# First RWKV block: value weights centred from four buffers in other gaps, and the gate weight product taken apart on TensorE

## The chip, the cores and the metric

The kernel runs on the 8 cores of one Trainium2 chip, each core on one batch row of 4096 tokens x 1024 channels; the cores exchange nothing. The metric is the device time of the slowest core in microseconds (us). Each core has TensorE (PE, with its weight loads PEld), VectorE (DVE), ScalarE (ACT), GpSimd (POOL) and SyncE (SP), which only issues DMAs here. POOL issues DMAs as well, on a queue of its own.

## The reference, cut to what matters

Four residual sub-layers run one after the other: attention, a slot FFN, an RWKV block, the FFN again. The change lies in the first work of the RWKV block:

```
xv = x + xx * (maa_v + mv);  xg = x + xx * (maa_g + mg)
v = xv @ Wv
g = tanh(xg @ gate_w1) @ gate_w2
y = wkv6(r, k, v, wdec, u)
mu = y.mean(-1); var = y.var(-1)            # per head of 64
yn = (y - mu) / sqrt(var + 0.00064) * ln_g + ln_b
out = (yn * g) @ Wo
```

The mean over a head is linear in `v`, so the kernel takes it out of `Wv` ahead of time: each group of 64 columns of `Wv` is centred ("centred value weights"), row tile by row tile. The bias part of the norm is folded as well: `(gate_w2 * ln_b) @ Wo`, a 64 x 1024 matrix `gwo`, is computed once at the start of the block ("the gate weight product").

## The kernel before, in words

The RWKV sub-layer is `emit_attn_b`. It walks over 32 tiles of 128 tokens in 16 blocks of 256 (`n`); a block has two chunks of 128 (`c`). All work is named by tokens such as `("MX", n, pr, s)`, and `around(n, eng)` lists by hand, for each engine, in which order the tokens of a block stand. Each engine executes its list in order and waits on semaphores (`Ev`). What matters here, in block 0:

- `P2` adds the result of the FFN to a tile of x; `LS`, `LR`, `LN` are the layer norm (DVE, POOL, ACT); `LT` transposes it; `XX` is the token shift difference (POOL), `XA` its product with `maa_x` (ACT), `XXX` their sum (DVE), `LA` the low-rank projection of it (PE, then ACT).
- `MX n,pr,s` is the data-dependent mix: PE makes a PSUM tile, DVE multiplies by xx (L2423), POOL adds x (L1948). `pr` 0 is for decay and key, `pr` 1 for value and receptance, `pr` 2 for the gate. Two PSUM pairs `bB` and two SBUF tiles `b_m` alternate.
- `DW`, `K n,o2`, `R n,o2`, `V n,c,h` are projections on PE (L2021, L2035, L2045), each into one of two banks `bF` which ACT empties. `PW n,o2` is the decay: PE, an exponential on ACT (L2286), a cumulative sum on DVE (L2444), which frees the bank.
- `MU q`, DVE, scales keys and receptances of chunk q (from L2458 on), and PE's `KT`, `W`, `V` and `Y` of that chunk follow it.
- `centre(dc)`, DVE: a `reduce_sum` over each head (L2349) and one `scalar_tensor_tensor` (L2351) from a 128 x 1024 f32 tile of `bWv`, which SP loaded (L2690), to `Wv[:, dc]`. There are eight. Two f32 buffers, `xr[0]` and `xr[1]`, alternate. Two calls of `centre` stand ahead of each of DVE's `MX 0,1,s`.
- At `GATE`, which is `MX 0,1,3`: PE transposes the 64 x 1024 product of gate weights and bias (L2164), DVE copies it (L2525), and PE multiplies it by `Wo` in two halves of 8 matmuls (L2171) through one PSUM bank, each half cast by DVE into `gwo` (L2530) before PE goes on.
- SP, in order: two small tables, three 64 x 1024 loads for the gate weights, stores of x tiles 0 and 1, loads of x tiles 2 and 3 (L2662), the eight `bWv` loads, then a wait for the last `centre` and the loads and stores that follow. POOL's queue carries, from before the block, large weight loads, then the block's own small weights (L2546).

Of the kernel before, what the change touches and what calls it, by code (L numbers as in the profile page):

```python
# [280 lines left out]
def build(nc, sh):  # L281
# [1356 lines left out]
    def emit_attn_b(x_in, x_mid, x_out, bw_pre, nx):  # L1638
# [251 lines left out]
               for i, (k, n) in enumerate(wparts.items())}  # L1890
        e_w.update({k: bw_pre[k] for k in "kro"})
        e_w["sm"] = Ev(ctx, "wld0", range(2), 16)
        e_wv = [Ev(ctx, f"wld{i + 1}", range(i, 8, 2), 16) for i in range(2)]
        e_cv = Ev(ctx, "b_cv", range(8))
        e_cvm = Ev(ctx, "b_cvm", range(8))
        e_ini = Ev(ctx, "b_ini", ["dve"])
# [57 lines left out]
                mm[:].rearrange("p (o q) -> p o q", o=4),  # L1954
                hf[n % 2][:, 4 * s:4 * s + 4, :], ALU.add)

        GATE = ("MX", 0, 1, 3)

        def pe(t):
            for tok in order["pe"]:  # L1960
# [114 lines left out]
                elif k == "W":  # L2075
                    q, hh = tok[1], tok[2]
                    c = q % 2
                    psW = p_free(t, tok)
                    if hh == 0:
                        d_["MU"].wait_ge(t, ("MU", q))  # L2080
                        a_["RB"].wait_ge(t, ("RB", q))
                    for j in range(4):
                        hp = 4 * hh + j
                        for par in range(2):
                            r0 = 64 * par
                            mm = t.matmul(psW[:, par, j * 128:(j + 1) * 128],  # L2086
                                          kbase[r0:r0 + 64, hp, c, :],
                                          rbase[r0:r0 + 64, hp, c, :],
                                          start=True, stop=True,
                                          skip_group_check=True)  # L2090
                elif k == "E":
                    ps = f_free(t, tok)
                    q = tok[1]
                    c = q % 2
                    a_["KT"].wait_ge(t, ("KT", q))
                    for h in range(NH):
                        r0 = 64 * (h % 2)
                        mm = t.matmul(ps[r0:r0 + 64, (h // 2) * 64:(h // 2 + 1) * 64],
                                      kht[:, h * 64:(h + 1) * 64],
                                      vt[(q // 2) % 2][:, c, h * 64:(h + 1) * 64],  # L2100
                                      start=True, stop=True,
                                      skip_group_check=True)
                elif k == "Y":
                    q = tok[1]
                    c = q % 2
                    if q > 0:
                        d_["YN"].wait_ge(t, ("YN", q - 1))
                        a_["SB"].wait_ge(t, ("SB", q))
                    g_["DV"].wait_ge(t, ("DV", q))
                    d_["W"].wait_ge(t, ("W", q, 1))  # L2110
                    for par in range(2):
                        t.matmul(psY[:, par, :], identb[:],
                                 dv[:, par * 512:(par + 1) * 512],
                                 start=True, stop=False, skip_group_check=True)
                    for h in range(NH):
                        hp, par = h // 2, h % 2
                        t.matmul(psY[:, par, hp * 64:(hp + 1) * 64],
                                 Pb[:, hp // 4, par, hp % 4, :],
                                 vt[(q // 2) % 2][:, c, h * 64:(h + 1) * 64],
                                 start=False, stop=False, skip_group_check=True)  # L2120
                    for h in range(NH):
                        hp, par = h // 2, h % 2
                        r0 = 64 * par
                        mm = t.matmul(psY[:, par, hp * 64:(hp + 1) * 64],  # L2124
                                      rbase[r0:r0 + 64, hp, c, :],
                                      S_b[r0:r0 + 64, hp, :],
                                      start=False, stop=True,
                                      skip_group_check=True)
                elif k == "G":
                    ps = f_free(t, tok)  # L2130
                    q, par = tok[1], tok[2]
                    c = q % 2
                    a_["GW"].wait_ge(t, ("GW", q // 2))
                    gview = gd2[:].rearrange("p (a b j) -> p a b j", b=2, j=64)
                    mm = t.matmul(ps[:], gin[(q // 2) % 2][:, c * 128:(c + 1) * 128],
                                  gview[:, :, par, :], start=True, stop=True)
                elif k == "YT":
                    ps = f_free(t, tok)
                    d_["G"].wait_ge(t, ("G", tok[1], 1))
                    pst = ps[:].bitcast(BF16)  # L2140
                    for dc in range(NDC):
                        mm = t.transpose(pst[:, dc * 128:(dc + 1) * 128],
                                         yg[:, dc * 128:(dc + 1) * 128], identb[:])
                else:
                    ps = f_free(t, tok)
                    q, h = tok[1], tok[2]
                    c = q % 2
                    if h == 0:
                        a_["YT"].wait_ge(t, ("YT", q))
                    for dc in range(NDC):  # L2150
                        t.matmul(ps[:], ygT[:, dc, c * 128:(c + 1) * 128],  # L2151
                                 Wo[:, dc, h * 512:(h + 1) * 512],
                                 start=(dc == 0), stop=False)
                    mm = t.matmul(ps[:], gin[(q // 2) % 2][:, c * 128:(c + 1) * 128],  # L2154
                                  gwo[:, h * 512:(h + 1) * 512],
                                  start=False, stop=True)
                p_[k].inc(mm, tok)
                if tok == GATE:

                    e_g2m.wait_ge(t, "mul")  # L2160
                    e_w["o"].wait_ge(t, 0)
                    pst = psY[:, 0, :].bitcast(BF16)
                    for dc in range(NDC):
                        mm = t.transpose(pst[:, dc * 64:(dc + 1) * 64],  # L2164
                                         yg[0:64, dc * 128:(dc + 1) * 128],
                                         identb[0:64, 0:64])
                    e_g2p.inc(mm, "tp")
                    e_g2v.wait_ge(t, "ev")
                    for h in range(2):
                        for dc in range(NDC):  # L2170
                            mm = t.matmul(psY[0:64, 1, :],  # L2171
                                          dv[:, dc * 64:(dc + 1) * 64],
                                          Wo[:, dc, h * 512:(h + 1) * 512],
                                          start=(dc == 0), stop=(dc == NDC - 1))
                        e_g2p.inc(mm, f"mm{h}")
                        e_g2v.wait_ge(t, f"cp{h}")

        def act(a):
            e_w["sm"].wait_ge(a, 1)
            for tok in order["act"]:  # L2180
                k = tok[0]
                if tok == ("LA", 0):
# [20 lines left out]
                elif k == "XA":  # L2203
                    n = tok[1]
                    g_["XX"].wait_ge(a, ("XX", n))
                    if n > 0:
                        p_["R"].wait_ge(a, ("R", n - 1, 3))
                    for oc in range(NDC):
# [130 lines left out]
        def dve(v):  # L2339
            ysv = ysq.rearrange("p (a b j) -> p a b j", a=2, j=64)  # L2340

            def centre(dc):

                x = xr[dc % 2]
                e_wv[dc % 2].wait_ge(v, dc)
                if dc > 0:
                    e_cv.wait_ge(v, dc - 1)
                x3 = x.rearrange("p (h j) -> p h j", j=64)
# [6 lines left out]

            for tok in order["dve"]:
                k = tok[0]
                if k == "MX" and tok[1] == 0 and tok[2] == 1:
                    centre(2 * tok[3])
                    centre(2 * tok[3] + 1)  # L2360
                if tok == ("XXX", 0):
                    v.memset(lr[32:64, :], 1.0)
                    v.memset(lr[64:97, :], 1.0)
# [17 lines left out]
                    v.tensor_tensor(gw2, ysq[0:64, :], xr[0][0:64, :], ALU.mult)  # L2381
                    e_g2m.inc(v.tensor_tensor(yg[0:64, :], ysq[0:64, :],
                                              xr[1][0:64, :], ALU.mult), "mul")
                if k not in dve_k:
                    continue
                if k == "P2":
# [136 lines left out]
                if tok == GATE:  # L2523
# [1 line left out]
                    e_g2v.inc(v.tensor_copy(dv[:, 0:512],  # L2525
                                           psY[:, 0, :].bitcast(BF16)[:, 0:512]),
                             "ev")
                    for h in range(2):
                        e_g2p.wait_ge(v, f"mm{h}")
                        e_g2v.inc(v.tensor_copy(gwo[0:64, h * 512:(h + 1) * 512],  # L2530
                                               psY[0:64, 1, :]), f"cp{h}")

        def pool(gp):
            gp.memset(mhalf[:], -0.5)
# [114 lines left out]
        def sp(s_):  # L2649
# [31 lines left out]
            e_lg.inc(s_.dma_start(out=xr[1][0:64, :], in_=dram["blnb"][:, :]), 2)  # L2681
            for g in range(2):
                st2(g)
            for g in range(2):
                ldx(g + 2)
            e_g2m.wait_ge(s_, "mul")
            for dc in range(8):
                if dc >= 2:
                    e_cv.wait_ge(s_, dc - 2)
                e_wv[dc % 2].inc(s_.dma_start(  # L2690
                    out=xr[dc % 2], in_=dram["bWv"][dc * 128:(dc + 1) * 128, :]), dc)
            e_cv.wait_ge(s_, 7)
            ldr(0)
            ldr(1)
# [57 lines left out]
```

## Time and profile before

| | before |
|---|---|
| median of 3 runs | 2113.41 us (2112.73 to 2114.83) |
| profiled execution, its own time | 2113.81 us |
| span of its slowest core (core 6) | 2112.3 us |
| spans of the other cores | 2103.4 to 2109.7 us |
| mean granted clock, core 6 | 0.882 of full |
| busy in the span: PE, DVE, ACT, POOL | 79%, 65%, 51%, 42% |
| chain that ended last: PE, DVE, issue, ACT, POOL | 54%, 17%, 12%, 8%, 5% |

The chain that ended last is followed back from the last instruction. "Issue" is time in which an engine waited for nothing that the profile shows. The RWKV sub-layer starts at 764.3 us in core 6's span.

### The profile page before, as it was taken

How to read it: one execution, taken by the hardware profiler on the slowest of the kernel's cores; microseconds unless marked ns; L12 is line 12 of the kernel's file. 1: busy time of each engine (PE TensorE's matmuls, PEld its weight loads, DVE VectorE, ACT ScalarE, POOL GpSimd, SP SyncE). 2: the span in 40 equal slices, each digit the busy share in tenths (PEclk: the TensorE clock that was granted, in tenths of full speed). 3: DMA queues.
4: the chain of work that ended last, by engine and by line, in shares of the span. 5: the costliest groups of instructions: out<-in, count | busy, mean ns of one | idle time of the engine just before them, and what ended most of it. 6: DMA issues, size and time to landing. Idle time of an engine off the chain costs nothing.

```text
span 2112.3 us, 43090 instructions; the slowest of 8 cores (2103.4 to 2112.3 us)
## 1 busy us (share of the span) xinstructions
PE 1661.7 (79%) x14611; PEld 957.9 (45%) x14790; DVE 1374.5 (65%) x2325; ACT 1071.5 (51%) x1707; POOL 879.0 (42%) x748
## 2 busy tenths in 40 slices
PE   5999999998878634788777887887877878767756
PEld 2445455454434322455444555444544545534431
DVE  5466757565367547576776767777677766657747
ACT  0267585766455411565445654556645556426520
POOL 3011111110032123666676766767667766643200
PEclk9999999999889855899989998889988889879965
DMA  9636656466299993011211211111112111059679
GB/s 186 120 86 133 149 127 164 116 151 153 91 208 283 257 195 116 31 61 61 71 57 55 81 61 71 61 67 64 71 71 71 51 61 58 24 159 331 200 259 333
DMA packets 94328, 262.15 MB, mean 124 GB/s; under 512 B 12897, under 2 KB 29282, under 8 KB 93732
## 3 DMA queue, kind: packets, MB, share of 16 engines
q1 hardware_dynamic: 52404, 176.89, 24.5%
q0 software_dynamic: 37104, 65.72, 17.6%
q10 hardware_dynamic: 4608, 16.78, 2.2%
q8 instruction: 126, 2.06, 0.4%
q14 instruction: 86, 0.70, 0.1%
HBM read 232.00 MB, written 80.48 MB: 148 GB/s over the span
## 4 chain that ended last, share of the span: by engine, by line
PE 54%; DVE 17%; issue 12%; ACT 8%; POOL 5%; DMA 3%; DVEq 1%; ACTq 0%; POOLq 0%; SPq 0%
PE bF L2035 11%; PE aF L496 6%; PE bF L2151 6%; PE aF L537 5%; PE bF L2045 4%; PE aS L569 3%; PE aO L552 3%; ACT Wslot L606 3%; POOL xout L1948 2%; ACT hfeat L2272 2%; DVE b_kbase L2459 1%; PE aF L504 1%; POOL htok L2623 1%; DVE b_m L2423 1%; ACT b_vt L2279 1%
## 5 line engine op out<-in xcount | busy, mean ns | idle before, releaser
L606 ACT ACTIVATE Wslot<-aS,cvals_s 128x1024 bf16<-128x1024 f32 (+1 forms) x352 | 301.3, 909 | 127.5 <-PE aS L569 127.0
L1948 POOL TENSOR_TENSOR xout<-b_m,b_hf 128x1024 bf16<-128x1024 bf16 x128 | 249.6, 1967 | 94.0 <-DVE b_m L2423 93.8
L2035 PE MATMUL bF<-xout,Wslot 128*128 128x256 bf16 x2048 | 246.6, 276 | 32.3 <-ACT hfeat L2272 19.3
L2035 PEld LDWEIGHTS bF<-xout,Wslot 128*128 128x128 bf16 x2048 | 195.1, 99 | 68.2 <-issue 43.7
L2423 DVE TENSOR_TENSOR b_m<-bB,b_xx 128x1024 bf16<-128x1024 f32 x128 | 152.6, 1211 | 2.4 <-POOL xout L1948 1.7
L2151 PE MATMUL bF<-Wslot,b_ygT 128*128 128x512 bf16 x479 | 131.7, 423 | 16.1 <-issue 7.4
L2272 ACT ACTIVATE hfeat<-bF 128x512 bf16<-128x512 f32 x128 | 76.2, 595 | 131.1 <-PE bF L2035 131.1
L569 PE MATMUL aS<-aQf,aKf 64*128 64x512 bf16 (+3 forms) x768 | 118.3, 337 | 18.9 <-ACT Wslot L606 12.2
L537 PE MATMUL aF<-Wslot,aOf 128*128 128x512 bf16 x481 | 119.4, 392 | 6.3 <-issue 3.0
L2045 PE MATMUL bF<-Wslot,xout 128*128 128x512 bf16 x481 | 118.9, 385 | 4.7 <-ACT hfeat L2272 1.6
L804 POOL TENSOR_SCALAR ave<-amv 128x1 f32<-128x1 f32 x36 | 9.2, 255 | 258.6 <-DVE amv L622 258.6
L552 PE MATMUL aO<-aVaug,Wslot 128*128 128x65 bf16 x2144 | 106.9, 197 | 7.2 <-DVE Wslot L689 6.9
L2612 POOL TENSOR_TENSOR b_rk<-hfeat 128x1024 bf16<-128x1024 bf16 x32 | 68.9, 2153 | 100.9 <-ACT hfeat L2272 100.7
L2328 ACT ACTIVATE xout<-bY 128x1024 f32<-128x1024 f32 x32 | 32.5, 1015 | 147.6 <-PE bY L2124 147.6
L552 PEld LDWEIGHTS aO<-aVaug,Wslot 128*128 128x128 bf16 x2144 | 86.8, 99 | 42.1 <-issue 21.9
L2444 DVE TENSOR_TENSOR_SCAN b_cib<-b_m,bF 128x512 f32<-128x512 bf16 x64 | 78.2, 1221 | 40.5 <-ACT bF L2286 40.3
L2642 POOL TENSOR_TENSOR b_rstd<-b_gv,b_mhalf 128x16 f32<-128x16 f32 x32 | 97.5, 3047 | 4.7
L2479 DVE TENSOR_TENSOR b_Pb<-bB,maskB_s 128x1024 bf16<-128x1024 f32 x64 | 78.1, 1220 | 30.6 <-PE bB L2086 30.4
L2392 DVE TENSOR_TENSOR xin<-bF,xin 128x512 f32<-128x512 f32 x64 | 44.1, 691 | 81.5 <-PE bF L1975 71.9
L676 DVE TENSOR_TENSOR xout<-aF,xout 128x512 f32<-128x512 f32 x64 | 44.1, 690 | 73.3 <-PE aF L537 68.1
L2521 DVE TENSOR_TENSOR xin<-bF,xin 128x512 f32<-128x512 f32 x64 | 44.2, 691 | 66.9 <-PE bF L2154 65.0
L2151 PEld LDWEIGHTS bF<-Wslot,b_ygT 128*128 128x128 bf16 x512 | 51.4, 107 | 77.0 <-issue 37.0
(363 smaller groups left out, 3793.5 us busy)
## 6 DMA issues: line engine op xcount, KB each, us to landing
xin<-x1d SPq DMA_DIRECT2D x64, 512.0 KB, 6.3
xin<-x SPq DMA_DIRECT2D x32, 512.0 KB, 6.7
xout<-x SPq DMA_DIRECT2D x32, 512.0 KB, 6.1
x1d<-xout SPq DMA_DIRECT2D x32, 512.0 KB, 3.8
x2d<-xin SPq DMA_DIRECT2D x32, 512.0 KB, 2.8
xin<-x2d SPq DMA_DIRECT2D x32, 512.0 KB, 3.3
x3d<-xin SPq DMA_DIRECT2D x32, 512.0 KB, 2.6
xin<-x3d SPq DMA_DIRECT2D x30, 512.0 KB, 9.0
```

The source lines that it names most:

```text
L496: mm = t.matmul(ps[:], w[:, dc, o * 128:(o + 1) * 128], hf[b % 2][:, dc, :], start=(dc == 0), stop=(dc == NDC - 1))
L537: mm = t.matmul(ps[:], Of[:, dc, tt * 128:(tt + 1) * 128], Wo[:, dc, h * 512:(h + 1) * 512], start=(dc == 0), stop=(dc == NDC - 1))
L552: mm = t.matmul(psO[par][:, qt * 65:qt * 65 + 65], prob(g)[:, kt, par * 512 + qt * 128: par * 512 + (qt + 1) * 128], Vaug[:, kt, 2 * p + p ...
L569: mm = t.matmul(psS[i % 2][:, par, 0:512 - qo], Kf[64 * par:64 * par + 64, p, k * 128:(k + 1) * 128], Qf[b % 2][64 * par:64 * par + 64, p, ...
L606: e_ex.inc(a.activation(Pk[:, :, qo:512], psS[i % 2][:, :, 0:512 - qo], AF.Exp, bias=cvals[:, 1:2], scale=0.125), s)
L1948: return eng.tensor_tensor(dst, mm[:].rearrange("p (a o q) -> p a o q", a=2, o=2), hf[n % 2][:, 2 * s:2 * s + 2, :].unsqueeze(1).broadcast_to(
L2035: mm = t.matmul(ps[:, o * 256:(o + 1) * 256], w[:, dc, oc * 128:(oc + 1) * 128], mixb[:, sl, dc, :], start=(dc == 0), stop=(dc == NDC - 1))
L2045: mm = t.matmul(ps[:], mixb[:, 0, dc, c * 128:(c + 1) * 128], Wv[:, dc, h * 512:(h + 1) * 512], start=(dc == 0), stop=(dc == NDC - 1))
L2151: t.matmul(ps[:], ygT[:, dc, c * 128:(c + 1) * 128], Wo[:, dc, h * 512:(h + 1) * 512], start=(dc == 0), stop=False)
L2272: ins = a.activation(dst[:, 2 * o2:2 * o2 + 2, :], bank(tok)[:].rearrange("p (a q) -> p a q", q=256), AF.Identity)
L2423: ins = v.tensor_tensor(m4, src.rearrange("p (a q) -> p a q", a=2), xx[:, 2 * s:2 * s + 2, :].rearrange("p a q -> p (a q)").unsqueeze(1).b ...
L2642: ins = gp.tensor_tensor(rstd[:], gv[:], mhalf[:, 0:1].broadcast_to([128, 16]), ALU.pow)
```

## The change

Three edits, all in the start of the RWKV sub-layer.

1. `bWv` tiles have four buffers: `xout[:, 1]`, `xout[:, 2]` (which `mixb` takes over from the first `MX` on), `xr[0]`, `xr[1]`. SP issues tiles 0 and 1 directly after the two stores, ahead of the loads of x tiles 2 and 3; then tiles 2 and 3; a tile dc >= 4 waits for `centre(dc - 4)`. DVE runs `centre` 0 to 3 ahead of `XXX 0`, 4 and 5 ahead of `MX 0,0,0`, 6 ahead of `PW 0,0`, 7 ahead of `PW 0,1`.
2. The gate weight product: the transposes and DVE's copy are at `MX 0,0,3`; PE's 16 matmuls by `Wo` are at `MX 0,2,0`, into two banks, with no wait between the halves; DVE's two casts are ahead of `MU 0`; PE's `Y 0` waits for them.
3. ACT's wait for the small tables (`sm`) is put from the start of its program to `XA 0`, which reads `maax`.

```diff
 e_w["sm"] = Ev(ctx, "wld0", range(2), 16)
-e_wv = [Ev(ctx, f"wld{i + 1}", range(i, 8, 2), 16) for i in range(2)]
+e_wv = [Ev(ctx, f"b_wv{i}", range(i, 8, 4), 16) for i in range(4)]
+wvs = [xout[:, 1, :], xout[:, 2, :], xr[0], xr[1]]
 e_cv = Ev(ctx, "b_cv", range(8))
...
-GATE = ("MX", 0, 1, 3)
+GATE, GATE2 = ("MX", 0, 0, 3), ("MX", 0, 2, 0)
...
                 a_["SB"].wait_ge(t, ("SB", q))
+            else:
+                e_g2v.wait_ge(t, "cp1")
             g_["DV"].wait_ge(t, ("DV", q))
...
             e_g2m.wait_ge(t, "mul")
-            e_w["o"].wait_ge(t, 0)
             pst = psY[:, 0, :].bitcast(BF16)
...
             e_g2p.inc(mm, "tp")
+        elif tok == GATE2:
             e_g2v.wait_ge(t, "ev")
+            e_w["o"].wait_ge(t, 0)
             for h in range(2):
                 for dc in range(NDC):
-                    mm = t.matmul(psY[0:64, 1, :],
+                    mm = t.matmul(psY[0:64, 1 - h, :],
                                   dv[:, dc * 64:(dc + 1) * 64],
...
                 e_g2p.inc(mm, f"mm{h}")
-                e_g2v.wait_ge(t, f"cp{h}")
 def act(a):
-    e_w["sm"].wait_ge(a, 1)
     for tok in order["act"]:
...
             g_["XX"].wait_ge(a, ("XX", n))
+            if n == 0:
+                e_w["sm"].wait_ge(a, 1)
             if n > 0:
...
-        x = xr[dc % 2]
-        e_wv[dc % 2].wait_ge(v, dc)
+        x = wvs[dc % 4]
+        e_wv[dc % 4].wait_ge(v, dc)
         if dc > 0:
...
         k = tok[0]
-        if k == "MX" and tok[1] == 0 and tok[2] == 1:
-            centre(2 * tok[3])
-            centre(2 * tok[3] + 1)
+        if tok == ("MX", 0, 0, 0):
+            centre(4)
+            centre(5)
+        elif tok in (("PW", 0, 0), ("PW", 0, 1)):
+            centre(6 + tok[2])
+        if tok == ("MU", 0):
+            for h in range(2):
+                e_g2p.wait_ge(v, f"mm{h}")
+                e_g2v.inc(v.tensor_copy(gwo[0:64, h * 512:(h + 1) * 512],
+                                       psY[0:64, 1 - h, :]), f"cp{h}")
         if tok == ("XXX", 0):
...
                                       xr[1][0:64, :], ALU.mult), "mul")
+            for dc in range(4):
+                centre(dc)
         if k not in dve_k:
...
                      "ev")
-            for h in range(2):
-                e_g2p.wait_ge(v, f"mm{h}")
-                e_g2v.inc(v.tensor_copy(gwo[0:64, h * 512:(h + 1) * 512],
-                                       psY[0:64, 1, :]), f"cp{h}")
...
         st2(g)
-    for g in range(2):
-        ldx(g + 2)
-    e_g2m.wait_ge(s_, "mul")
     for dc in range(8):
-        if dc >= 2:
-            e_cv.wait_ge(s_, dc - 2)
-        e_wv[dc % 2].inc(s_.dma_start(
-            out=xr[dc % 2], in_=dram["bWv"][dc * 128:(dc + 1) * 128, :]), dc)
+        if dc == 2:
+            for g in range(2):
+                ldx(g + 2)
+            e_g2m.wait_ge(s_, "mul")
+        if dc >= 4:
+            e_cv.wait_ge(s_, dc - 4)
+        e_wv[dc % 4].inc(s_.dma_start(
+            out=wvs[dc % 4], in_=dram["bWv"][dc * 128:(dc + 1) * 128, :]), dc)
     e_cv.wait_ge(s_, 7)
```

VectorE, from the gate weights' two products (64x1024) on; L2409 and L2422 are `XXX 0`, L2392 and L2405 are `P2`, the `b_gn` and `Wslot` pairs are `centre`, the first `b_m` is `MX 0,0,0`. Before:

```order
L2382 TENSOR_TENSOR htok<-xout,xin 64x1024
L2409 TENSOR_TENSOR xout<-xout,b_hf0 128x2048
L2392 TENSOR_TENSOR xin<-bF1,xin 128x512
L2392 TENSOR_TENSOR xin<-bF0,xin 128x512
...
L2423 TENSOR_TENSOR b_m0<-bB0,b_xx 128x1024
L2423 TENSOR_TENSOR b_m1<-bB1,b_xx 128x1024
```

and now, where one pair stands for two in each place (four `centre` ahead of `XXX 0`, two behind `P2`):

```order
L2393 TENSOR_TENSOR htok<-xout,xin 64x1024
L2353 TENSOR_REDUCE b_gn<-xout 128x16
L2355 SCALAR_TENSOR_TENSOR Wslot0<-b_gn,xout 128x1024
...
L2422 TENSOR_TENSOR xout<-xout,b_hf0 128x2048
L2405 TENSOR_TENSOR xin<-bF1,xin 128x512
...
L2353 TENSOR_REDUCE b_gn<-xout 128x16
L2355 SCALAR_TENSOR_TENSOR Wslot0<-b_gn,xout 128x1024
...
L2436 TENSOR_TENSOR b_m0<-bB0,b_xx 128x1024
```

Four centrings have come ahead of `XXX 0`, and two between `P2` and the first mix.

TensorE, from `MX 0,1,2` (the first row) to `R 0,0` (the last); L2035 and L2036 are `K 0,2`, then `K 0,3`, then `R 0,0`. Before:

```order
L2000 MATMUL bB<-b_lr,b_mw2B 128x256 x4
L2035 MATMUL bF<-xout,Wslot 128x256 x16
L2057 MATMUL bF<-b_din,b_gd 128x256 x2
L2000 MATMUL bB<-b_lr,b_mw2B 128x256 x4
L2164 MATMUL bY<-identb_s,htok 128x64 x8
L2171 MATMUL bY<-Wslot,htok 64x512 x16
L2035 MATMUL bF<-xout,Wslot 128x256 x16
L2057 MATMUL bF<-b_din,b_gd 128x256 x2
L2008 MATMUL bB<-b_lrC,b_mw2C 128x256 x4
L1969 MATMUL bF<-identb_s,htok 128x128 x8
L2008 MATMUL bB<-b_lrC,b_mw2C 128x256 x4
L2057 MATMUL bF<-b_din,b_gd 128x256 x2
```

and now:

```order
L2001 MATMUL bB<-b_lr,b_mw2B 128x256 x4
L2036 MATMUL bF<-xout,Wslot 128x256 x16
L2058 MATMUL bF<-b_din,b_gd 128x256 x2
L2001 MATMUL bB<-b_lr,b_mw2B 128x256 x4
L2036 MATMUL bF<-xout,Wslot 128x256 x16
L2058 MATMUL bF<-b_din,b_gd 128x256 x2
L2009 MATMUL bB<-b_lrC,b_mw2C 128x256 x4
L2175 MATMUL bY<-Wslot,htok 64x512 x16
L1970 MATMUL bF<-identb_s,htok 128x128 x8
L2009 MATMUL bB<-b_lrC,b_mw2C 128x256 x4
L2058 MATMUL bF<-b_din,b_gd 128x256 x2
L2036 MATMUL bF<-xout,Wslot 128x256 x16
```

The 16 matmuls by `Wo` have gone from ahead of `K 0,3` to behind `PW 0,2` and `MX 0,2,0`, and the transposes have left the piece for a place in front of it.

SyncE's DMA issues, from the two stores of x tiles on. Now:

```order
L2676 DMA x2d<-xin 128x1024 x2
L2700 DMA xout<-bWv 128x1024 x2
L2671 DMA xin<-x1d 128x1024 x2
L2700 DMA xin<-bWv 128x1024 x2
L2700 DMA xout<-bWv 128x1024 x2
L2700 DMA xin<-bWv 128x1024 x2
L2683 DMA xin<-x2d 128x1024 x2
```

Before, all eight `bWv` loads stood behind the loads from `x1d`; two are now ahead of them.

## Rows read from the trace of the kernel before

**Rows 1.** The page: the span of the slowest core.

```profile
span 2112.3 us, 43090 instructions; the slowest of 8 cores (2103.4 to 2112.3 us)
```

**Rows 2.** Windows, core 6: busy us (x instructions) by engine, PEclk, DMA share, GB/s.

```profile
788.37:808.40 20.03, 7.39 (x40) 3.45 (x41) 12.65 (x14) 1.55 (x3) 8.78 (x7) 0.59 0.28 70
808.40:822.20 13.80, 8.35 (x50) 5.25 (x51) 13.17 (x14) 2.39 (x5) 4.71 (x5) 0.75 0.44 146
822.20:845.26 23.06, 12.14 (x46) 5.72 (x47) 14.50 (x14) 2.45 (x4) 4.82 (x3) 0.50 0.49 165
845.26:851.88 6.62, 5.66 (x36) 3.58 (x37) 1.22 (x1) 2.33 (x4) 0.00 (x0) 0.76 0.01 2
```

**Rows 3.** Waits of PE (808 to 846) and DVE (779 to 852): us, times, longest.

```profile
PE bY L2171 <- DVE htok L2525: 8.9, 1, 8.9
PE bF L2035 <- DVE b_cib L2444: 5.5, 1, 5.5
...
DVE xout L2409 <- ACT xout L2209: 9.1, 1, 9.1
```

**Rows 4.** Timeline of DVE: start, us, instruction, [idle before <- releaser].

```profile
788.37 1.23 DVE L2409 TENSOR_TENSOR xout<-xout,b_hf 128x2048 bf16<-128x2048 bf16 x1 [9.12 <-ACT xout L2209]
...
799.17 2.34 DVE L2423 TENSOR_TENSOR b_m<-bB,b_xx 128x1024 bf16<-128x1024 f32 x2
...
806.94 2.40 DVE L2351 SCALAR_TENSOR_TENSOR Wslot<-b_gn,xin 128x1024 bf16<-128x1024 f32 x1
...
814.59 1.22 DVE L2349 TENSOR_REDUCE b_gn<-xin 128x16 f32<-128x1024 f32 x1
...
819.71 1.21 DVE L2423 TENSOR_TENSOR b_m<-bB,b_xx 128x1024 bf16<-128x1024 f32 x1
820.84 1.21 DVE L2444 TENSOR_TENSOR_SCAN b_cib<-b_m,bF 128x512 f32<-128x512 bf16 x1
...
839.80 0.68 DVE L2530 CAST b_gwo<-bY 64x512 bf16<-64x512 f32 x1 [3.84 <-PE bY L2171]
...
866.52 0.85 DVE L2458 TENSOR_TENSOR b_khf<-hfeat,b_res 128x1024 bf16<-128x1024 bf16 x1
```

**Rows 5.** Timeline of PE.

```profile
813.61 0.61 PE L2000 MATMUL bB<-b_lr,b_mw2B 33*128 33x256 bf16 x4
...
822.20 3.57 PE L2035 MATMUL bF<-xout,Wslot 128*128 128x256 bf16 x16 [5.45 <-DVE b_cib L2444]
...
857.48 1.89 PE L2045 MATMUL bF<-Wslot,xout 128*128 128x512 bf16 x8 [0.73 <-ACT hfeat L2272]
```

**Rows 6.** Timelines of ACT and POOL.

```profile
772.84 1.28 ACT L2229 ACT_TABLE_LOAD   x1 [28.57 <-DMA b_td<-btd]
...
825.87 0.60 ACT L2272 ACTIVATE hfeat<-bF 128x512 bf16<-128x512 f32 x1 [8.75 <-PE bF L2035]
...
800.53 7.72 POOL L1948 TENSOR_TENSOR xout<-b_m,b_hf 128x1024 bf16<-128x1024 bf16 x4 [0.92 <-DVE b_m L2423]
```

**Rows 7.** Timeline of SP: start and length of DMA issues.

```profile
767.21 1.27 SPq L2667 DMA_DIRECT2D x2d<-xin  x2
...
780.40 47.18 SPq L2690 DMA_DIRECT2D xin<-bWv  x8
...
841.99 14.07 SPq L2662 DMA_DIRECT2D xin<-x1d  x2
```

**Rows 8.** DMA issues from 767.7, 780.35 and 841: KB, us from issue to landing.

```profile
x2d<-xin SPq DMA_DIRECT2D x2, 512.0 KB, 11.7
...
xin<-bWv SPq DMA_DIRECT2D x1, 512.0 KB, 13.9
...
xin<-x1d SPq DMA_DIRECT2D x1, 512.0 KB, 3.4
```

**Rows 9.** DMA queues between 773 and 777: packets, MB, share of 16 engines.

```profile
q1 hardware_dynamic: 292, 1.02, 82.8%
q0 software_dynamic: 302, 0.15, 27.9%
```

## The prediction, as put on record before the run

> **What bounds the kernel now.** I read the page first: the slowest core's span is 2112.3 us [rows 1], and its profiled execution took 2113.81 us, 1.5 us around the span and 0.4 above the median of the three runs shown. The chain that ended last changes engine all the time, so a us saved counts only where that chain stands at that moment. The change lies between about 764 and 870 us, so I cut that piece into windows whose ends are instructions that TensorE and VectorE must reach in order. They run from the start of `XXX 0` (788.37) to the first `DW` matmul (808.40), to `K 0,2` (822.20), to `K 0,3` (845.26), to `R 0,0` (851.88) [rows 2]. What lies behind `R 0,0` is a steady pattern of 16 blocks that this change touches in one place only, so I let a shift of `R 0,0` pass to the end of the kernel one for one.
>
> In the second and third window VectorE is busy 13.17 of 13.80 us and 14.50 of 23.06; TensorE is busy 8.35 and 12.14, at a granted clock of 0.75 and 0.50 (half is the 1.2 GHz level) [rows 2]. The waits name who holds TensorE: 8.9 us for VectorE's copy at L2525, which stands behind all eight centrings, and 5.5 for the cumulative sum L2444 [rows 3]. Ahead of that, VectorE itself stands still for 9.1 us before `XXX 0`, waiting for ScalarE's `XA` [rows 3, 4]. So the start of the block is bound by the centrings from 805 to 835 and then by the gate product, while a gap lies open at 779.25 to 788.37.
>
> **The change part by part.** One centring is a reduce and a `scalar_tensor_tensor`; two of them took 819.71 - 814.59 = 5.1 us [rows 4], so 2.55 us each.
>
> *Four centrings ahead of `XXX 0`.* VectorE is free at 788.37 - 9.12 = 779.25 [rows 4]. If the tiles were there, four centrings would end at 779.25 + 10.3 = 789.6, 1.2 us later than `XXX 0` starts now. But tiles 2 and 3 are asked for only behind the loads of x tiles 2 and 3: SP's `bWv` issues begin at 780.40 [rows 7], which the change does not move forward for them, because the loads of x ahead of them wait for the stores of x to land. The first of them landed 13.9 us after its issue [rows 8], at 794.3. So what decides is how fast SP's queue drains. The row: between 773 and 777 both queues had work, and SP's queue (q1) moved 1.02 MB in 4 us, 292 packets beside 302 of POOL's queue (q0) [rows 9]. The packets went about one for one, and SP's are larger, so it got most of the bytes. At 0.255 MB/us a tile of 0.52 MB takes 2.06 us. The stores are issued at 767.21 and some 0.65 later [rows 7] and the second lands 11.7 us after its issue [rows 8], at 779.6. Tiles 0 and 1 now stand in the queue directly behind them, at work from then on, then x 2 and 3, then tile 2, the fifth: 779.6 + 5 x 2.06 = 789.9, and tile 3 at 792.0. `centre(2)` starts at 790.0, `centre(3)` ends at 795.1, and `XXX 0` starts there, **6.7 us later** than now. Bounds: 1.2 below, and above 14.5, by the first rival.
>
> The Trainium skill, DMA: Bandwidth & Descriptors, section Queues, rings and completion order, says that each DMA engine goes round between the queue rows that have work, packet by packet. The one-for-one count above agrees with it. By it q1 keeps its pace while q0 works through small packets, which is the 6.7; by a plain sharing of time the tiles would come later, which is the first rival.
>
> *Cover.* What these transfers push back is q0's load of the small weights. The first mix needs them, but VectorE reaches it only at 795.1 + 10.8 + 5.1 = 811.0. I cost this at nothing; if they came after 811 it would cost us for us.
>
> *Two centrings ahead of `MX 0,0,0`.* `P2` and `MX 0,0,0` follow `XXX 0` now after 799.17 - 788.37 = 10.8 us [rows 4], of which TensorE's and ScalarE's `LA` are most. The centrings come behind that: **+5.1**, no cover.
>
> *First `DW` to `K 0,2`.* `K 0,2` waits for the cumulative sum `PW 0,0`, and starts 822.20 - 820.84 = 1.36 after it [rows 4, 5]. Now four centrings stand ahead of that sum, then one. `MX 0,1,1`'s matmuls come 813.61 - 808.40 = 5.2 after `DW` and take 0.6 [rows 5], the multiply ends at 7.1, the reduce at 8.3. The `scalar_tensor_tensor` then meets POOL's add of the same mix. Four such adds take 7.72 us, 1.9 each [rows 6], so this one runs from 7.3 to 9.2. The one centring that overlapped such an add had its `scalar_tensor_tensor` at 806.94 take 2.40, not some 1.2, and it ended (809.3) about 1.1 after the adds did (800.53 + 7.72 = 808.25) [rows 4, 6]. So I let it end at 9.2 + 1.1 = 10.3, and `K 0,2` start at 11.7: 13.8 - 11.7 = **-2.1**. Without the overlap it would be -2.8.
>
> The Trainium skill, SBUF — State Buffer, section SBUF: two separate sides, says that a VectorE instruction with two SBUF inputs and a GpSimd one that reads SBUF exclude each other for a whole instruction. The 2.40 agrees. It speaks against the new places, since `centre(6)` and `centre(7)` start right behind a mix; by the rule the sum is what stands here, without it 0.7 us less.
>
> *`K 0,2` to `K 0,3`.* Now 23.06 us [rows 2]: four centrings, two mixes, the copy, two times 8 matmuls and two casts of 0.68 [rows 4]. Afterwards `K 0,3` waits only until ScalarE has emptied `K 0,2`'s bank: 825.87 + 0.60 - 822.20 = 4.3, with 0.1 for the step 4.4 [rows 5, 6]. **-18.7.** `centre(7)` runs beside it; `PW 0,1` is ready for `PW 0,2` about when `K 0,3` ends, so no wait takes its place.
>
> *`K 0,3` to `R 0,0`.* Now 6.62, with TensorE idle for 0.96 of it [rows 2]. The 16 matmuls of the gate product come in. They have as many columns as two `V` of 1.89 us [rows 5]: 3.8. The idle goes, since this work covers the wait for `PW 0,2`. TensorE has then been busy since `K 0,2`, so I let `K 0,3` run 0.6 shorter. 6.62 + 3.8 - 0.96 - 0.6 = 8.9: **+2.2**. At 1.2 GHz the same columns take 2 x 3.57 = 7.1 [rows 5].
>
> *Casts ahead of `MU 0`.* `MU 0` starts at 866.52, and `KT` and `W` on TensorE and POOL's `DV` follow from it [rows 4]; two casts of 0.68 are **+1.3**, between 0 and 1.4. What `Y 0` newly waits for is done by then.
>
> *The wait for the small tables.* ScalarE's first work starts at 772.84, held by the load of `b_td` [rows 6]; it could start some 2 us earlier, and `XA` with it. With `XXX 0` behind the centrings nothing waits for `XA`: 0. If the tiles came early it would take nothing off either, as VectorE is then busy until 789.6.
>
> Sum: 6.7 + 5.1 - 2.1 - 18.7 + 2.2 + 1.3 = **-5.5 us**. Against its own 2113.8 that is 2108.3; against the median, 2107.9.
>
> **The rivals.**
>
> - *The transfers share time, not packets.* Tile 2 takes the old place of tile 0 (landed 794.3 [rows 7, 8]) with two more transfers ahead of it, each 3.3 x 0.52 / 1.02 = 1.7 us of the 16 engines (3.3 is 82.8% of 4 us, for 1.02 MB [rows 9]). It lands at 797.7, `XXX 0` starts at 802.9, 14.5 late: 2115.7, within 0.2%. For it: both queues are full until past 790. Against it: the count of packets.
> - *Slower.* The same place, later: VectorE stands in front of tile 2 with `XXX 0` and everything else behind it. It becomes a loss of over 0.2% (4.2 us) when `XXX 0` is 16.4 us late, that is when tile 2 lands after 799.6, 19 us past its issue. If two more transfers cost 3.4 us each, what a load alone needed at 842 [rows 7, 8], it lands at 801.1, and the time is 2119.1. Against it: 3.4 contains a start-up that a full queue hides.
> - *The gate product at 1.2 GHz.* If the granted clock falls in the short idle before `K 0,2` and stays down, +3.3 for the 16 matmuls and +0.6 for `K 0,3`: 2111.8. For it: 0.50 through the whole third window [rows 2]; against it: TensorE no longer idles there.
> - *The tiles come early.* `XXX 0` only 1.2 late: 2102.4.
>
> The loads of x behind the last centring could also bind. The first was issued at 841.99 and landed 3.4 later [rows 7, 8], 6.5 before `R 0,0`; with `R 0,0` 6.8 us earlier and the last centring some 1.5 later it would have almost no slack. A gain beyond the forecast is likely cut there.
>
> **How the numbers follow.** Forecast 0.47, early tiles 0.10, shared time 0.20, slow gate product 0.13, slower 0.10. The forecast's own range is 2105 to 2111. The whole range takes in the early tiles at the lower end and most of shared time at the upper: 2102 to 2115. A difference of 0.2%, 4.2 us, is about what a measurement of this kernel can tell from none; the forecast lies only 1.3 us beyond it. Faster 0.54, same 0.35, slower 0.11.
>
> **What would show it.** In the changed profile, at core times like these: tile 2 landing near 790 and `XXX 0` starting near 795; 15.9 us from `XXX 0` to `MX 0,0,0`; 11.7 from `DW` to `K 0,2`, with `centre(6)`'s second instruction near 2 us; 4.4 from `K 0,2` to `K 0,3`; 16 gate matmuls in under 4 us behind it; `MU 0` directly behind two casts. The prediction is wrong if VectorE's wait for tile 2 reaches past 797, if a load of x holds `P2` after `R 0,0`, or if the shift of `R 0,0` is taken back in the blocks that follow.

## The result, and the profile after

| | before | changed | ratio, 95% interval |
|---|---|---|---|
| median, first measurement | 2114.12 us | 2122.55 us | 1.0038 (1.0027 to 1.0048) |
| median, second, beside other runs | 2116.0 us | 2122.22 us | 1.0022 (1.0012 to 1.0033) |

The change made the kernel 0.2 to 0.4% slower. The forecast was 2107.9 us against 2113.4, in a range of 2102 to 2115: wrong in sign. (Medians are over all runs of a kernel; a ratio leaves disturbed runs out.)

The page and the same cuts as in [rows 2], in the profiled execution of the changed kernel, whose slowest core is core 0, not 6:

```profile
span 2115.7 us, 43266 instructions; the slowest of 8 cores (2107.2 to 2115.7 us)
```

```profile
797.20:822.34 25.14, 7.73 (x48) 4.05 (x49) 17.24 (x21) 1.55 (x3) 8.78 (x7) 0.57 0.17 46
822.34:833.52 11.18, 8.00 (x50) 5.29 (x51) 6.10 (x7) 2.38 (x5) 4.87 (x5) 0.78 0.01 1
833.52:837.53 4.01, 4.00 (x23) 2.41 (x23) 3.91 (x3) 0.74 (x2) 1.92 (x1) 0.57 0.00 0
837.53:846.08 8.55, 7.82 (x54) 4.47 (x53) 3.67 (x4) 4.41 (x9) 2.12 (x1) 1.00 0.74 252
```

The four windows were forecast as 25.1, 11.7, 4.4 and 8.9 us; before they were 20.03, 13.80, 23.06 and 6.62. So from `XXX 0` to `R 0,0` the change does what was said, 63.5 us became 48.9. The loss lies ahead of this piece and behind it. Ahead, VectorE's timeline (start, us, instruction, idle before and releaser), against [rows 4]:

```profile
776.28 1.21 DVE L2393 TENSOR_TENSOR htok<-xout,xin 64x1024 bf16<-64x1024 f32 x1
781.69 1.22 DVE L2353 TENSOR_REDUCE b_gn<-xout 128x16 f32<-128x1024 f32 x1 [4.20 <-DMA xout<-bWv]
...
792.08 1.22 DVE L2353 TENSOR_REDUCE b_gn<-xin 128x16 f32<-128x1024 f32 x1 [5.17 <-DMA xin<-bWv]
...
797.20 1.22 DVE L2422 TENSOR_TENSOR xout<-xout,b_hf 128x2048 bf16<-128x2048 bf16 x1
```

VectorE stood 4.2 us for tile 0 and 5.2 for tile 2. Behind `R 0,0`, the casts, `MU 0`, and POOL's `XX 1` (L2596) beside it, then TensorE:

```profile
860.72 1.27 DVE L2370 CAST b_gwo<-bY 64x512 bf16<-64x512 f32 x2
861.91 0.67 DVE L2471 TENSOR_TENSOR b_khf<-hfeat,b_res 128x1024 bf16<-128x1024 bf16 x1
862.51 1.21 DVE L2472 SCALAR_TENSOR_TENSOR b_kbase<-b_res,hfeat 128x1024 bf16<-128x1024 bf16 x1
863.64 4.08 DVE L2474 TENSOR_TENSOR b_rbase<-hfeat,b_res 128x1016 bf16<-128x1016 bf16 x1
```

```profile
862.67 4.51 POOL L2596 TENSOR_TENSOR b_xx<-b_hf 128x2048 bf16<-128x2048 bf16 x1 [1.66 <-ACT b_hf L2203]
872.82 1.91 POOL L2632 TENSOR_TENSOR htok<-b_vt,b_dsb 128x1024 bf16<-128x1024 bf16 x1 [5.64 <-DVE b_dsb L2481]
```

```profile
867.87 0.82 PE L2066 MATMUL bF<-identb_s,b_khf 128*128 128x128 bf16 x8 [4.81 <-DVE b_rbase L2474]
...
869.16 3.05 PE L2046 MATMUL bF<-Wslot,xout 128*128 128x512 bf16 x8
```

The last product of `MU 0` took 4.08 us; before, the same instruction:

```profile
868.43 0.68 DVE L2461 TENSOR_TENSOR b_rbase<-hfeat,b_res 128x1016 bf16<-128x1016 bf16 x1
```

It ended at 867.72, 0.54 us behind POOL's subtraction (867.18), which is most of one run of its own (0.68); the distance is 0.54 us on all eight cores. TensorE idled 4.81 us for it, and the next `V` took 3.05 instead of 1.89 us. A window over that `V` has a granted clock of 0.59, where the one ahead of it had 1.00:

```profile
861.00:867.80 6.80, 2.06 (x14) 0.86 (x11) 6.72 (x5) 1.94 (x5) 4.52 (x2) 1.00 0.19 77
867.80:872.00 4.20, 4.13 (x24) 2.01 (x25) 1.23 (x1) 1.98 (x2) 0.00 (x0) 0.59 0.00 0
```

One core of one execution is a poor measure: the spans of the eight cores of one execution differ by 8 to 22 us, and the block starts within a spread of up to 14 us. So all runs are compared by this table, read from the timelines of all eight cores: us from the core's first `P2`, mean over the cores. The last column is the duration of that product, the same on all eight.

```
                     XXX 0  MX 0,0,0  first V  MU 0   KT 0   Y 0    XXX 1  XXX 15   product
before                22.3    33.1     90.1    99.1  101.8  107.5  108.7  1019.2     0.7
changed               33.6    49.5     88.0    98.2  104.2  111.6  112.7  1025.6     4.1
changed, again        34.3    50.1     88.4    98.6  104.5  112.3  113.5  1023.8     4.1
e1_casts_early        35.2    51.2     89.8    98.8  101.6  107.2  108.4  1020.5     0.7
e2_two_behind         22.7    45.1     83.5    93.7   99.6  107.4  108.5  1020.7     4.1
e3_gate_only          22.6    33.4     81.5    92.4   98.3  106.0  107.2  1019.3     4.1
e4_centre_only        34.7    50.7     97.6   106.6  109.4  115.0  116.2  1027.9     0.7
e5_gate_casts_early   21.7    32.5     81.0    91.5   94.2   99.8  101.1  1011.5     0.7
e7_and_sp             22.0    32.8     81.3    90.3   93.1   98.7  100.0  1010.5     0.7
e9_tiles_first        30.7    46.7     85.2    95.4  101.4  108.9  110.0  1021.9     4.1
e10_table_wait        21.3    32.0     80.5    89.5   92.3   97.9   99.1  1012.1     0.7
e11_two_early         22.3    33.2     74.9    83.9   86.7   92.2   93.5  1006.0     0.7
```

In the changed kernel `XXX 0` is 11.3 us late, the first `V` 2.1 us early, `KT 0` 2.4 late, `Y 0` 4.1 late.

### The profile page after: what moved, and what is told of

It reads as the page before. It is cut to its first block, busy times and chain, and to the rows that moved or that the text cites. A ratio compares the mean times of both kernels' runs of the same rounds, so it can differ in the third digit from the quotient of the medians.

```text
span 2115.7 us, 43266 instructions; the slowest of 8 cores (2107.2 to 2115.7 us)
## 1 busy us (share of the span) xinstructions
PE 1688.1 (80%) x14790; PEld 954.6 (45%) x14790; DVE 1378.9 (65%) x2325; ACT 1071.6 (51%) x1707; POOL 879.3 (42%) x748
## 3 DMA queue, kind: packets, MB, share of 16 engines
q8 instruction: 126, 2.06, 0.4%
## 4 chain that ended last, share of the span: by engine, by line
PE 53%; DVE 16%; issue 11%; ACT 7%; DMA 6%; POOL 5%; DVEq 1%; ACTq 0%; SPq 0%; another core or an unknown queue 0%; POOLq 0%
PE bF L2036 10%; PE bF L2154 6%; PE aF L496 6%; PE aF L537 5%; PE bF L2046 4%; PE aS L569 4%; PE aO L552 3%; ACT Wslot L606 2%; POOL xout L1949 2%; DMA Wslot<-fWihT_h 2%; DVE b_cib L2457 2%; DVE b_kbase L2472 2%; ACT hfeat L2276 2%; POOL htok L2632 1%; PE aF L504 1%
## 5 line engine op out<-in xcount | busy, mean ns | idle before, releaser
L2036 PE MATMUL bF<-xout,Wslot 128*128 128x256 bf16 x2048 | 245.5, 275 | 18.5 <-ACT hfeat L2276 8.3
L2036 PEld LDWEIGHTS bF<-xout,Wslot 128*128 128x128 bf16 x2048 | 194.6, 98 | 65.1 <-issue 41.2
L2154 PE MATMUL bF<-Wslot,b_ygT 128*128 128x512 bf16 x512 | 142.4, 429 | 8.2 <-ACT b_vt L2283 6.2
L2046 PE MATMUL bF<-Wslot,xout 128*128 128x512 bf16 x512 | 124.8, 388 | 2.4 <-ACT hfeat L2276 2.0
L552 PEld LDWEIGHTS aO<-aVaug,Wslot 128*128 128x128 bf16 x2144 | 87.1, 100 | 41.8 <-issue 21.3
L2405 DVE TENSOR_TENSOR xin<-bF,xin 128x512 f32<-128x512 f32 x64 | 44.0, 691 | 82.0 <-PE bF L1976 81.0
L676 DVE TENSOR_TENSOR xout<-aF,xout 128x512 f32<-128x512 f32 x64 | 44.1, 691 | 68.6 <-PE aF L537 63.5
```

The costliest lines, as they stand in the source:

```text
L552: mm = t.matmul(psO[par][:, qt * 65:qt * 65 + 65], prob(g)[:, kt, par * 512 + qt * 128: par * 512 + (qt + 1) * 128], Vaug[:, kt, 2 * p + p ...
L2036: mm = t.matmul(ps[:, o * 256:(o + 1) * 256], w[:, dc, oc * 128:(oc + 1) * 128], mixb[:, sl, dc, :], start=(dc == 0), stop=(dc == NDC - 1))
L2046: mm = t.matmul(ps[:], mixb[:, 0, dc, c * 128:(c + 1) * 128], Wv[:, dc, h * 512:(h + 1) * 512], start=(dc == 0), stop=(dc == NDC - 1))
L2154: t.matmul(ps[:], ygT[:, dc, c * 128:(c + 1) * 128], Wo[:, dc, h * 512:(h + 1) * 512], start=(dc == 0), stop=False)
```

## The experiments

**e1, the casts moved.** Edit to the changed kernel:

```diff
-if tok == ("MU", 0):
+if tok == ("P2", 5, 1):
```

> The changed kernel with the two casts ahead of P2 5,1, where VectorE idled for 4.4 us, not ahead of MU 0. Theory A (the casts push MU 0's last product under POOL's XX 1, and the two exclude each other: it took 4.08 us, not 0.68): MU 0 starts 1.3 earlier, the product takes 0.7 again, KT comes some 4.5 us earlier, and the time is 4 to 5 us below the changed kernel's, a ratio to before of 1.0015 to 1.002. Rival B (the product is long for another reason, as that the block now starts at another time): the casts' 1.3 us at most come back, ratio 1.003 or more.

Measured, as a ratio to the kernel before, here and below: 0.9995 (0.9969 to 1.0020). The product is back at 0.7 us:

```profile
862.32 1.27 DVE L2370 CAST b_gwo<-bY 64x512 bf16<-64x512 f32 x2
866.80 0.69 DVE L2405 TENSOR_TENSOR xin<-bF,xin 128x512 f32<-128x512 f32 x1 [3.21 <-PE bF L1976]
...
869.32 0.68 DVE L2474 TENSOR_TENSOR b_rbase<-hfeat,b_res 128x1016 bf16<-128x1016 bf16 x1
```

```profile
869.37 4.09 POOL L2596 TENSOR_TENSOR b_xx<-b_hf 128x2048 bf16<-128x2048 bf16 x1 [1.66 <-ACT b_hf L2203]
```

Here the product starts 0.05 us ahead of POOL's subtraction and is not held. `MU 0` to `KT 0` is 2.8 us again, not 6.0, and `XXX 1` comes 4.3 us earlier than in the changed kernel although this run's `XXX 0` was 1.6 later. Rival B is out and theory A holds as to what lengthens the product: the place of the casts. The whole time's interval is too wide to size it.

**e2, two of the four centrings behind `XXX 0`.**

```diff
-for dc in range(4):
+for dc in range(2):
     centre(dc)
...
+if tok == ("P2", 2, 0):
+    centre(2)
+    centre(3)
```

> The changed kernel with centring 2 and 3 behind XXX 0, ahead of P2 2,0, where VectorE idled for 4.2 us. Theory C (the wait for tile 2 in front of XXX 0 is the larger part of the loss): XXX 0 starts some 9 to 11 us earlier, the first mix some 8 earlier as the centrings do not quite fit into the idle time, and the time is about 8 us below the changed kernel's, a ratio to before near 1.000. Rival (the tiles themselves hold VectorE wherever they are read): under 4 us, ratio 1.002 or more.

Measured: 1.0015 (0.9988 to 1.0043). `XXX 0` came 10.9 us earlier, as expected, but the first mix only 4.4: VectorE now stands behind `XXX 0` for tiles 2 and 3, which land no earlier: 30.2 and 32.8 us after the first `P2` in the mean, against 28.3 and 30.5 in the changed kernel. At `XXX 1` 4.2 us are left of the 8 expected, which is nearer the rival (under 4) than the theory.

**e3, the gate product's move alone**, on the kernel before: the hunks of the change that concern `GATE`, `GATE2`, the casts and `Y 0`.

> The kernel before with the gate product taken apart as in the change and nothing else: the centrings, the two buffers and the table wait stay. Theory D (the gate product's move is worth what the forecast gave the whole of K 0,2 to K 0,3, and the centrings' new places are what lost it): K 0,3 starts 4 to 5 us after K 0,2, PW 0,2 is then held by the centrings, R 0,0 is 10 to 14 us earlier, 8 to 11 less at the end as the loads of x behind the last centring bind: ratio 0.995 to 0.997. With MU 0's product under XX 1 as in the changed kernel, some 4 less: 0.997 to 0.999. Rival (the centrings hold VectorE anyway until 834, and the gate matmuls come at 1.2 GHz): under 2 us, ratio 0.999 or more.

Measured: 1.0011 (0.9984 to 1.0038), above both of theory D's figures, and the size that the rival gave. But the rival's reason is out: on the slowest core `K 0,3` comes 4.5 us after `K 0,2`, the 16 gate matmuls take 3.64 us at a granted clock of 1.00, and in the mean the first `V` is 8.6 us earlier. The rest is lost behind it: 10.9 us to `MU 0`, not 9.0, and the product at 4.1. What is left at `XXX 1` is 1.5, and at `XXX 15` nothing.

**e4, the centrings' move alone** (and the table wait), on the changed kernel with the gate product as before.

> The changed kernel with the gate product as before, at MX 0,1,3 and with its waits: only the centrings, the buffers and the table wait are changed. Theory D: XXX 0 is 10 late, two centrings add 5 ahead of the first mix, and only 6 to 8 come back behind it: 7 to 9 us slower than before, ratio 1.0035 to 1.0045. Rival (the centrings' new places are neutral and the gate's move is what lost): ratio 1.000 to 1.002.

Measured: 1.0051 (1.0034 to 1.0068), `XXX 1` 7.5 us later than before. By itself the centrings' part of the change loses more than the whole change does (4.0 there), and the gate product's move, even with its casts at `MU 0`, takes 3.5 of it back; the rival is out.

**e5, e3 with the casts early** (the edit of e1).

> The kernel before with the gate product taken apart, and the two casts ahead of P2 5,1 instead of MU 0. Theory A with D: MU 0's last product takes 0.7 and not 4.1, KT comes 4 to 5 us earlier than with the gate's move alone, XXX 1 is 5 to 7 us earlier than before, and the ratio to before is 0.997 to 0.998. Rival: the kernel's end moves in steps, and what is gained at XXX 1 is lost by XXX 15: ratio 0.999 or more.

Measured: 0.9960 (0.9946 to 0.9973). `XXX 1` is 7.6 us earlier than before, somewhat more than expected, and `XXX 15` 7.7, so the rival is out. e3 and this run differ in the place of the casts alone, which is worth 6.1 us at `XXX 1` here. A new wait shows on its slowest core:

```profile
845.64 0.69 DVE L2399 TENSOR_TENSOR xin<-bF,xin 128x512 f32<-128x512 f32 x1 [7.09 <-DMA xin<-x1d]
```

**e7, e5 with SP's order changed.**

```diff
 for dc in range(8):
     if dc >= 2:
         e_cv.wait_ge(s_, dc - 2)
+    if dc == 7:
+        st2(2)
+        st2(3)
...
+ldx(4)
 e_cv.wait_ge(s_, 7)
```

> The run before this one, with SP storing x tiles 2 and 3 ahead of the last value tile's load and loading x tile 4 ahead of its wait for the last centring. Theory E (with the gate product gone, the loads of x behind the last centring hold P2 4 and P2 5): MU 0 follows the first V after 9.1 us as before and not after 10.9, so 2 us less than the run before this one, ratio 0.996 to 0.997. Rival (only the order of the loads changes, and nothing waits for them): no difference.

Measured: 0.9957 (0.9942 to 0.9972). The first `V` to `MU 0` is 9.0 us as before, not 10.5 as in e5, and `XXX 1` 1.1 us earlier. The place of the wait is shown; its worth in the whole time is below what the two ratios can separate.

**e8, the changed kernel again.**

> The changed kernel itself, in more runs beside the kernel before. In the profiled executions the start of block 1 (XXX 1, counted from the first P2 of the block) is 4.0 us later in the mean over the cores, and XXX 15 is 6.4 later. If that is the whole of the change, the ratio is 1.002 to 1.004 here as well. Rival: the first measurement was drawn high by other things than the change, and the ratio is 1.001 or less.

Measured: 1.0022 (1.0012 to 1.0033), `XXX 1` 4.8 us late. The loss stands; its size lies between the two measurements.

**e9, value tiles 2 and 3 ahead of x tiles 2 and 3**, on the changed kernel (one run).

```diff
 if dc == 2:
+    e_g2m.wait_ge(s_, "mul")
+if dc == 4:
     for g in range(2):
         ldx(g + 2)
-    e_g2m.wait_ge(s_, "mul")
```

> The changed kernel with value tiles 2 and 3 ahead of x tiles 2 and 3 in SP's queue. Theory F (a tile's place in the queue sets when it lands, some 3 us a place): tile 2 is third and not fifth, XXX 0 starts 4 to 6 us earlier, near 28.5 after the first P2 against 33.6 in the mean. Rival (what holds tile 2 is its late issue and POOL's queue, not the two loads ahead): under 2 us earlier.

Measured: `XXX 0` at 30.7, so 2.9 us earlier than in the changed kernel's first profile and 3.6 than in its second. That lies between theory and rival. Tile 2 was issued 13.8 us after the first `P2` and landed at 25.2, in the changed kernel at 14.5 and 28.3 (means over the cores): two places in the queue, with the issue 0.7 us earlier, are worth some 3 us.

**e10, e7 with the table wait at `XA 0`.**

> The gate product apart, its casts early and SP's order (the run before), and now ScalarE's wait for the small tables at XA 0. With no centring ahead of XXX 0, ScalarE's chain holds it, so the wait counts: XXX 0 2 us earlier than 22.0 after the first P2, and 2 us less at XXX 1, ratio to before about 0.995. Rival (the 2 us are lost to a weight load or to P2 of the next tiles): ratio as without it, 0.996.

Measured: 0.9950 (0.9930 to 0.9970). `XXX 0` moved by 0.7 us in the mean, to 21.3 on seven cores and 21.4 on the eighth; the 2 us were not there to win. In the kernel before it had been 21.3 on three cores already: on these three ScalarE's first instruction waits for a layer-norm term from POOL, on the other five for the load of `b_td`. In e10 POOL's term is what is left. In the kernel before, that instruction starts 8.0 us after the first `P2` on core 6 [rows 6] and 5.8 on core 2:

```profile
763.42 1.28 ACT L2229 ACT_TABLE_LOAD   x1 [26.32 <-POOL b_nm L2575]
```

**e11, e10 with centrings 0 and 1 ahead of `XXX 0`**, from `xout[:, 1]` and `xout[:, 2]`; the other six use `xr` and stand at `MX 0,1,s`. SP loads tiles 0 and 1 ahead of x tiles 2 and 3, as in the changed kernel.

```diff
+for dc in ((2, 3), (4, 5), (6,), (7,))[tok[3]]:
+    centre(dc)
...
+centre(0)
+centre(1)
```

> As the run beside it, with centring 0 and 1 ahead of XXX 0, from the two buffers that the early tiles can have, and the other six at MX 0,1,s (two, two, one, one). Theory G (the early place is good for the two tiles that land in time): tiles 0 and 1 are centred 15 to 22 us after the first P2, XXX 0 starts 1 to 2 us later than beside it, the first V some 4 earlier, and the ratio is 0.993 to 0.994. Rival (tile 1 lands too late, and XXX 0 loses what is gained behind it): ratio 0.995 or more.

Measured: 2101.86 against 2116.2 us, 0.9933 (0.9919 to 0.9946), the fastest kernel of the study. On its slowest core:

```profile
779.02 1.22 DVE L2355 TENSOR_REDUCE b_gn<-xout 128x16 f32<-128x1024 f32 x1 [4.70 <-DMA xout<-bWv]
...
784.15 1.22 DVE L2422 TENSOR_TENSOR xout<-xout,b_hf 128x2048 bf16<-128x2048 bf16 x1
```

`XXX 0` is 1.0 us later than in e10, the first `V` 5.6 earlier. Theory G holds: the gap ahead of `XXX 0` was real, but it fits two tiles.

## Why the prediction was wrong

1. *Four centrings ahead of `XXX 0`: +6.7 forecast, +11.3 measured* in the mean (10.8 on core 6, from which the rows came). The step that failed is the landing of tile 2. It was forecast at 789.9, 25.0 us after core 6's first `P2`; it came at 28.3 in the mean over the cores. (1.2 us more come from core 6 itself: its old `XXX 0` stood at 23.5, not at the mean of 22.3, see e10.) I divided bytes by the rate of one 4-us window. In such a window on core 0, 782 to 786, the rate is there again, with an equal count of packets as in [rows 9]:

```profile
q1 hardware_dynamic: 291, 1.07, 80.4%
q0 software_dynamic: 308, 0.10, 24.4%
```

   But it does not hold over the stretch. On core 1, from the landing of the second store to that of tile 2 (775.1 to 789.3), q1 moved 0.18 MB/us, not 0.255, and q0 had two packets for each of q1's:

```profile
q1 hardware_dynamic: 710, 2.58, 54.5%
q0 software_dynamic: 1409, 0.83, 47.6%
```

   On core 0 the second store was down at 777.3, and between 777 and 779.5 q1 moved only 0.34 MB, 0.14 MB/us:

```profile
q1 hardware_dynamic: 93, 0.34, 56.0%
```

   Then tiles 0 and 1, the two x tiles and tile 2 landed at 781.6, 783.3, 786.4, 788.6 and 791.9, from tile 0 on some 2.6 us apart and not 2.06. The issues with their time to landing, of tile 0 and of tile 2:

```profile
xout<-bWv SPq DMA_DIRECT2D x1, 512.0 KB, 13.8
...
xin<-bWv SPq DMA_DIRECT2D x1, 512.0 KB, 14.0
```

   Between 778 and 792 q1 moved 3.4 MB on this core, while tile 2 was the fifth of 0.52 MB, 2.6 together: by that count 0.8 MB of later loads had gone ahead of its last part. So there are three reasons, each read from the traces and in other shares on each core: a slower start, a lower rate beside q0, and bytes of later loads. No run takes them apart, and why q1 slows is open. The first rival, shared time, had tile 2 at 32.8 after the first `P2`; what was measured lies between it and the forecast. The old tile 0, issued at about the same point (14.9 us after the first `P2`, tile 2 now 14.5), took 13.9 us to land on core 6 and 13.4 in the mean, tile 2 now 13.8 in the mean. That would have been the better guess, but in part by luck: the old one had two loads ahead of it and the new one four, and in e9, with two again, it took 11.4.
2. *Two centrings ahead of `MX 0,0,0`, +5.1.* Right: 15.9 us from `XXX 0` to the first mix, on core 0 and in the mean.
3. *`DW` to `K 0,2`, -2.1.* 11.18 for 11.7. `centre(6)` had its second instruction at 1.90 us, for POOL's add beside it, so the overlap was there.
4. *`K 0,2` to `K 0,3`, -18.7; to `R 0,0`, +2.2.* Right: 4.01 for 4.4 and 8.55 for 8.9, the 16 gate matmuls in 3.64 us at a granted clock of 1.00. But core 6 was one of three slow ones here: from `XXX 0` to the first `V` the kernel before took 69.1 us on it and 67.8 in the mean, so 1.3 us of the gain are more than the mean core has.
5. *Casts ahead of `MU 0`, +1.3.* The casts are 1.3, and `MU 0` comes 10.2 after the first `V`, not 9.0. This is the second step that failed: what I left out is what stands behind them. The prediction weighed for the centrings what POOL does beside them, and not here. The casts push the last product of `MU 0` from just ahead of POOL's `XX 1` to just behind its start, and it waits for all of it: +3.4, and then +1.7 more up to `Y 0`, of which 1.2 are the `V` that TensorE runs at a granted clock of 0.59 behind an idle 4.8 us (its lower level, 1.2 GHz, is 0.50). e1, e3 and e5 show it: the product takes 4.1 wherever the casts are at `MU 0` and 0.7 wherever they are not. That POOL's subtraction is what holds it rests on the two ends, 0.54 us apart on every core; no run moved the subtraction. This one step is worth 4 to 6 us, the size of the whole forecast gain. The Trainium skill, SBUF — State Buffer, section SBUF: two separate sides, says that of a VectorE instruction with two SBUF inputs and a GpSimd one that reads SBUF, the one that starts first blocks the other for its whole length. The trace agrees with it in both orders: VectorE, second, is held 3.4 us; and POOL's subtraction, which started during L2472, took 4.51 and not the 3.59 of `XX 0`, which runs alone.
6. *The table wait, 0.* Right in the changed kernel; e10 shows that it is worth 0.7 us in the mean without the centrings.

Sum in the table: 11.3 late, then 13.4 won up to the first `V` (14.8 on core 6; the forecast was 13.5), then 1.2 + 3.3 + 1.7 lost up to `Y 0`, is 4.1 late. Behind that, `XXX 1` to `XXX 15` took 910.5 us before and 912.9 in the changed kernel, but 910.3 in its second profile. Of the rivals, the one that ends slower had its place at tile 2 and its threshold 16.4 us; the loss came with 11.3, because of step 5, which no rival named.

My assumption that a shift at `R 0,0` passes on one for one failed with it: in the stretch up to `XXX 1` two engines meet. From `XXX 1` to `XXX 15` it held within 2.5 us in every run.

## What to carry to other kernels

An instruction put in front of a chain moves everything behind it: look not only at its own length, but at which instruction of another engine each follower will now meet, above all where one with two SBUF inputs was just ahead of a long GpSimd one. A gap ahead of a wait is worth filling only with data that land within it. A transfer rate read from a few full microseconds of one core was too high here for a queue that had to start and to share: look at the landings of the old trace, on all cores, before dividing bytes by it. Where two halves of a change pull apart, run each alone: here one lost 0.5%, and the other, with its casts elsewhere, gained 0.4%, and with two centrings ahead of `XXX 0` instead of four, and SP's order changed as well, the whole gained 0.67%.

## What the runs showed that was not expected

- An instruction of 0.68 us took 4.08 in each of the eight cores, in every run that had the casts at `MU 0`. In the kernel before it starts 0.04 us ahead of POOL's subtraction on core 6 (868.43 and 868.47), and 0.05 to 0.09 us ahead on the others: it was spared by that margin.
- Counted from the first `P2`, `XXX 15` does not follow `XXX 1` smoothly. In the changed kernel six of the eight cores have it between 1025.5 and 1025.8, one at 1022.2 and one at 1029.0, though their `XXX 1` lie 110.5 to 116.1 apart; in e10 all eight lie between 1011.9 and 1012.7, in e11 at 1005.1 to 1005.3 or 1008.4 to 1008.6. The sub-layer's end moves in steps of some 3.3 us. Single cores fell out of this by 10 us or more (core 5 in e5, 1001.4, and in e7, 999.2). The cause was not tested. It does mean that a gain of 1 or 2 us at one place, as e7's and e10's, may or may not show in the time.
